# Eight of VectorE's code additions on ScalarE, eight rank evictions on VectorE, other one-hots, opening matmuls and a new step order

**Profile.** How to read it: one execution, slowest core, us unless ns; L and a number is a source line. 1 busy time by engine, 2 the same in 40 slices (tenths; PEclk the granted TensorE clock), 3 DMA queues, 4 the chain that set the end, 5 groups by cost and what they waited for, 6 DMA issues and landing times. The chain is left out here.

```text
span 221.8 us, 5066 instructions; the slowest of 8 cores (214.0 to 221.8 us)
## 1 busy us (share of the span) xinstructions
PE 169.6 (76%) x1988; PEld 135.5 (61%) x1988; DVE 178.8 (81%) x489; ACT 111.6 (50%) x219; POOL 55.8 (25%) x83
## 2 busy tenths in 40 slices
PE   0069999997998989888660599989976946787961
PEld 0037889885677979675330487978743725764750
DVE  1585388885773699899989999999999899999940
ACT  2135798105698963386562561535666752352220
POOL 0001026335620412320643003000160056001651
PEclk9999999999999999999996599999997995578555
DMA  4899992005448310310204790000000000000000
GB/s 119 259 318 328 328 267 86 3 34 208 185 115 284 95 50 3 123 65 3 102 19 182 195 270 16 4 0 4 3 18 0 3 1 24 3 0 0 24 24 15
DMA packets 10111, 20.96 MB, mean 95 GB/s; under 512 B 1891, under 2 KB 4579, under 8 KB 10084
## 3 DMA queue, kind: packets, MB, share of 16 engines
q1 hardware_dynamic: 7716, 14.59, 21.9%
q0 software_dynamic: 1792, 5.90, 6.8%
q10 hardware_dynamic: 576, 0.12, 0.3%
HBM read 14.71 MB, written 5.90 MB: 93 GB/s over the span
## 5 line engine op out<-in xcount | busy, mean ns | idle before, releaser
L791 PE MATMUL psG<-AT,HL 128*64 128x256 f16 (+5 forms) x768 | 39.9, 259 | 4.8 <-DVE AT L1300 2.8
L791 PEld LDWEIGHTS psG<-AT,HL 128*64 128x64 f16 x768 | 35.2, 111 | 8.6 <-DVE AT L1300 5.3
L686 PE MATMUL psT<-UM,NEIT 128*128 128x512 f16 (+3 forms) x128 | 22.4, 326 | 13.5 <-DVE NEIT L1232 13.0
L673 PE MATMUL psL<-H0A,AT 128*128 128x65 f32 x256 | 30.8, 276 | 0.3 <-DVE XC L1216 0.3
L673 PEld LDWEIGHTS psL<-H0A,AT 128*128 128x128 f32 x256 | 30.1, 194 | 0.8 <-issue 0.6
L1629 POOL DMA_INDIRECT out<-FR x16 | 17.3, 1080 | 48.1 <-DVE FR L1410 45.1
L686 PEld LDWEIGHTS psT<-UM,NEIT 128*128 128x128 f16 x128 | 12.6, 107 | 22.2 <-issue 15.9
L1273 DVE TENSOR_TENSOR VR<-psG,VR 128x512 f16<-128x512 f32 x32 | 21.3, 686 | 5.8 <-PE psG L722 5.6
L1300 DVE TENSOR_SCALAR AT<-POS 128x1024 f16<-128x1024 f16 (+9 forms) x46 | 23.6, 565 | 0.9 <-PE psG L791 0.8
L1600 POOL DMA_INDIRECT rows<-VR,IDX x16 | 16.8, 1049 | 26.8 <-DVE VR L1273 24.6
L986 ACT ACTIVATE POS<-psT 128x512 f16<-128x512 f16 x32 | 17.2, 602 | 11.1 <-PE psT L732 11.0
(11 more groups left out here) (153 smaller groups left out, 315.6 us busy)
## 6 DMA issues: line engine op xcount, KB each, us to landing
AT<-in_adjt SPq DMA_DIRECT2D x16, 512.0 KB, 12.1
RR<-rows SPq DMA_DIRECT2D x16, 256.0 KB, 3.8
FR<-rows SPq DMA_DIRECT2D x2, 528.0 KB, 6.6
X<-in_x SPq DMA_DIRECT2D x1, 512.0 KB, 6.2
rows<-VR,IDX POOLq DMA_INDIRECT x16, 2.9
out<-FR POOLq DMA_INDIRECT x16
CH<-in_ch SPq DMA_DIRECT2D x1, 128.0 KB, 14.2
CI<-in_ci SPq DMA_DIRECT2D x1, 96.0 KB
```

The source lines that it names most:

```text
L673: m = e.matmul(ps["L"][:, 65 * t:65 * t + 65], AT[:, slot(n), kk, t * P:t * P + P], H0A[:, T * b + 2 * kp + kk, :], start=(kp == kk == t = ...
L686: m = e.matmul(o[:, kk * P:COLS], half(t // 4)[:, at:at + P], UM[:, 0:COLS - kk * P], start=(kk == 0), stop=(kk == 3), skip_group_check=True)
L791: m = e.matmul(o[C * g:C * g + C, at:at + cols], HL[:, hl, b, k, :], OHB[:, n % 2, g, k * cols:k * cols + cols], start=(k == 0 and hl == 0 ...
```

**Timings so far.**

| | value |
|---|---|
| time, median of 3 (range) | 225.44 us (224.09 to 225.72) |
| profiled execution: its own time | 223.73 us |
| profiled execution: span of the slowest core / of all cores | 221.8 us / 214.0 to 221.8 us |
| TensorE busy | 169.6 us, 76% |
| VectorE busy | 178.8 us, 81%, 489 instructions |
| ScalarE busy | 111.6 us, 50% |
| GpSimd busy | 55.8 us, 25% |

**Computes.**

```python
h = relu(layernorm(x)); x = x + (adj / max(adj.sum(2), 1)) @ h
h = relu(layernorm(x))
neigh = (adj > 0) & ~eye
rank = cumsum(neigh) - neigh;  nb = neigh.sum(-1)
skip = where(nb > 10, (nb + 1) // 2, 1)
rem = neigh & (skip > 1) & (rank % skip == skip - 1) & mask
nd = where(rem | rem.T, 0, adj) > 0          # thinned neighbourhood
s = sort(where(nd[..., None], h[:, None], inf), axis=2)
agg = sum over tau in (.25, .5, .75) of w * (interpolated quantile tau of s, per channel)
out = relu((h + agg) @ W1 + b1) @ W2 + b2
x = x + out * mask
```

**Patch.**

- ScalarE takes eight of the 32 code additions: those of batch 1 for the upper 512 columns. TensorE first adds the ranks into the same PSUM bank with one more matmul, and ScalarE copies the bank to `VR`.
- VectorE takes eight of the 32 rank evictions: those of batch 0 for the lower 512 columns.
- The one-hots lie in the order tile, group, column. Pieces of more than two slots take one compare for both groups; the piece of two slots takes two compares with a number.
- `thin` has six small operations where it had eight. The overflow flags are reduced in one matmul and one ScalarE copy, and VectorE's `any` is gone.
- TensorE issues 32 matmuls of 384 columns, with results that nothing reads, ahead of its first step.
- `ORDER` is another one.

```diff
+DVE_RANKS = (0,)
...
 ORDER = (
-    "nAAWnAnADDDDDADMDAXUAAADDDDMTDBUDWDBRBAMAMDDDgTUDBBMAAMBBMAUBARUMWsNsMskSNsSNMsSDsDShsDssMAssDSDUsDs"
...
+    "AnAWnUADnADDADMDADDAAMDWDDTDMBADXDADBADRgBATMDDDBMMBABBUUBMMRkNsMSWSsSsNsNSSAMssDshsDsDsUssssSSADssD"
...
+        def by_vector(step):
+
+            return step[0] == "cum" and step[1] == 0 and step[3] in DVE_RANKS
+
+        def emptied(u):
+
+            first = [by_vector(s) for s in pl.t_steps[:u + 1]]
+            return (v_empty, sum(first)) if first[u] else (t_empty, u + 1 - sum(first))
+
...
+        def by_scalar(b, k, ch):
+
+            return b == 1 and ch == 1
+
+        def coded(b, k, ch):
+
+            own = by_scalar(b, k, ch)
+            done = sum(1 for s in steps[:steps.index(("sc", b, k, ch)) + 1] if s[0] == "sc" and by_scalar(*s[1:]) == own)
+            return (a_code if own else v_code), done
...
+                if by_scalar(b, k, ch):
+                    w.wait_ge(*emptied(t_use("cum", b, k, ch)))
+                    e.matmul(o[:, :], idh, VR[:, k, COLS * ch:COLS * ch + COLS], start=False, stop=False,
+                             skip_group_check=True)
                 e.matmul(o[:, :], idh, RM[:, k, COLS * ch:COLS * ch + COLS], start=False, stop=True,
                          skip_group_check=True).then_inc(p_sc, 1)
...
-            def flags(ch):
+            def flags():
 
                 w.wait_ge(o_flag, B)
-                o = t_free("flg", ch)
-                for j in range(4):
-                    for b in range(B):
-                        m = e.matmul(o[0:32, j * P:j * P + P], FLC[:, b, 4 * ch + j:4 * ch + j + 1].to_broadcast([P, 32]),
-                                     idh, start=(j == 0 and b == 0), stop=(j == 3 and b == 1), skip_group_check=True)
-                m.then_inc(t_full, 1)
+                w.wait_ge(v_pad, 1)
+                e.matmul(t_free("flg")[0:32, 0:B * T], UM[:, P:P + 32], FLC[:, :, :].rearrange("p b t -> p (b t)"),
+                         start=True, stop=True, skip_group_check=True).then_inc(t_full, 1)
...
                         for g in range(2):
+                            c0 = (2 * k + g) * cols
                             m = e.matmul(o[C * g:C * g + C, at:at + cols], HL[:, hl, b, k, :],
-                                         OHB[:, n % 2, g, k * cols:k * cols + cols], start=(k == 0 and hl == 0),
+                                         OHB[:, n % 2, c0:c0 + cols], start=(k == 0 and hl == 0),
                                          stop=(k == T - 1 and hl == 1), skip_group_check=True)
...
+            def keep_busy(times):
+
+                for _ in range(times):
+                    e.matmul(ps["S"][:, 0:COLS - P], UM[:, P:2 * P], UM[:, P:COLS], start=True, stop=True,
+                             skip_group_check=True)
+
+            w.wait_ge(v_pad, 1)
+            keep_busy(10)
+            w.wait_ge(v_nei, 1)
+            keep_busy(12)
+            w.wait_ge(d_x, 16)
+            keep_busy(10)
             w.wait_ge(d_um, 16)
-            w.wait_ge(v_pad, 1)
...
             def rank_distances(b, t):
 
+                w.wait_ge(*emptied(t_use("cum", b, t, 0)))
                 w.wait_ge(p_sc, 2 * T * b)
                 w.wait_ge(v_thin, 2 * b + t // 4 + 1)
                 e.activation(RM[:, t, :], VR[:, t, 0:N], ACT.Abs, bias=SK[:, 3, t:t + 1]).then_inc(a_abs, 1)
...
+            def codes(b, k, ch):
+
+                n = nth["sc", b, k, ch]
+                w.wait_ge(p_sc, n + 1)
+                e.activation(VR[:, k, COLS * ch:COLS * ch + COLS], ps[f"G{bank['G', 'sc', b, k, ch] % 2}"][:, :],
+                             ACT.Copy).then_inc(a_code, 1)
...
-            def flag_row(ch):
-                u = t_use("flg", ch)
+            def flagged():
+                u = t_use("flg")
                 w.wait_ge(t_full, u + 1)
-                e.activation(FLAG_ROW[0:1, 512 * ch:512 * ch + 512], t_bank(u)[0:1, :], ACT.Copy,
-                             accum_out=ANYS[0:1, ch:ch + 1]).then_inc(t_empty, 1)
+                e.activation(ANYS[0:1, :], t_bank(u)[0:1, 0:B * T], ACT.Copy, accum_out=ANY[0:1, :]).then_inc(t_empty, 1)
...
+            def ranked(b, t, ch):
+
+                u = t_use("cum", b, t, ch)
+                w.wait_ge(t_full, u + 1)
+                e.tensor_scalar(VR[:, t, COLS * ch:COLS * ch + COLS], t_bank(u), -UNMARK, None, ALU.add).then_inc(
+                    v_empty, 1)
...
-                e.tensor_scalar(sk, nb, 0.5, 0.25, ALU.mult, ALU.add).then_inc(v_in, own.up())
+                e.tensor_scalar(sk, nb, 0.5, 16777216.0, ALU.add, ALU.add).then_inc(v_in, own.up())
                 made_sk = own.n
                 e.scalar_tensor_tensor(out=cut, in0=nb, scalar=10.0, in1=nmk, op0=ALU.is_gt, op1=ALU.mult).then_inc(
                     v_in, own.up())
                 w.wait_ge(v_in, made_sk)
-                e.tensor_scalar(sk, sk, 8388608.0, None, ALU.add).then_inc(v_in, own.up())
-                w.wait_ge(v_in, own.n)
-                e.tensor_scalar(sk, sk, -8388608.0, None, ALU.add).then_inc(v_in, own.up())
-                w.wait_ge(v_in, own.n)
-                e.tensor_scalar(at, sk, 0.5, None, ALU.mult).then_inc(v_in, own.up())
-                e.tensor_scalar(mid, sk, -1.5, None, ALU.mult).then_inc(v_thin, 1)
+                e.tensor_scalar(at, sk, -16777216.0, 0.25, ALU.add, ALU.mult).then_inc(v_in, own.up())
+                e.tensor_scalar(mid, sk, -16777216.0, -0.75, ALU.add, ALU.mult).then_inc(v_thin, 1)
...
-                oh = OHB[:, n % 2, :, 0:T * cols].rearrange("p g (k c) -> p g k c", k=T)
+                oh = OHB[:, n % 2, 0:2 * T * cols].rearrange("p (k c) -> p k c", k=2 * T)
+                pos = POS[:, b].rearrange("p k g n -> p (k g) n")
                 at = 0
                 for blk, d0, nd, nn in CHUNKS[c][part]:
                     n0, _ = BLOCKS[blk]
-                    w.wait_ge(t_empty, filled(b, blk))
-                    if nd == 1:
-                        last = e.tensor_scalar(
-                            oh[:, :, :, at:at + nn], POS[:, b, :, :, n0:n0 + nn].rearrange("p k g n -> p g k n"),
-                            float(d0), None, ALU.is_equal)
+                    w.wait_ge(*filled(b, blk))
+                    if nd <= 2:
+                        for d in range(nd):
+                            last = e.tensor_scalar(oh[:, :, at + d * nn:at + d * nn + nn], pos[:, :, n0:n0 + nn],
+                                                   float(d0 + d), None, ALU.is_equal)
                     else:
                         i0 = IOTAS[d0]
                         w.wait_ge(d_last, LAST)
-                        for g in range(2):
-                            last = e.tensor_tensor(
-                                oh[:, g, :, at:at + nd * nn].rearrange("p k (d n) -> p k d n", n=nn),
-                                POS[:, b, :, g, n0:n0 + nn].unsqueeze(2).to_broadcast([P, T, nd, nn]),
-                                CI[:, i0:i0 + nd * nn].rearrange("p (d n) -> p d n", n=nn).unsqueeze(1).to_broadcast(
-                                    [P, T, nd, nn]), ALU.is_equal)
+                        last = e.tensor_tensor(
+                            oh[:, :, at:at + nd * nn].rearrange("p k (d n) -> p k d n", n=nn),
+                            pos[:, :, n0:n0 + nn].unsqueeze(2).to_broadcast([P, 2 * T, nd, nn]),
+                            CI[:, i0:i0 + nd * nn].rearrange("p (d n) -> p d n", n=nn).unsqueeze(1).to_broadcast(
+                                [P, 2 * T, nd, nn]), ALU.is_equal)
...
-            def any_flag():
-                w.wait_ge(t_empty, t_use("flg", 1) + 1)
-                e.tensor_tensor(ANY[0:1, :], ANYS[0:1, 0:1], ANYS[0:1, 1:2], ALU.add).then_inc(v_any, 1)
...
-                w.wait_ge(v_code, nth["sc", b, t, 1] + 1)
+                for sem_, count in sorted((coded(b, t, ch) for ch in range(2)), key=lambda c: c[1]):
+                    w.wait_ge(sem_, count)
...
```

More of the change, by code:

```diff
@@ L44 @@
 S_RING = 2
+DVE_RANKS = (0,)
 ORDER = (
-    "nAAWnAnADDDDDADMDAXUAAADDDDMTDBUDWDBRBAMAMDDDgTUDBBMAAMBBMAUBARUMWsNsMskSNsSNMsSDsDShsDssMAssDSDUsDs"
[L50 to L53, removed]
+    "AnAWnUADnADDADMDADDAAMDWDDTDMBADXDADBADRgBATMDDDBMMBABBUUBMMRkNsMSWSsSsNsNSSAMssDshsDsDsUssssSSADssD"
+    "DDTDDDlDSDUADDMDWRDBUFFMFdDBdBdMBdFgmFDTedBUUmmBHdUBUFmmdUBmeKUeKUmsktFsdKUFKMKdMMRvUsmNKdeKmsNdSdme"
+    "tNsmUmveLtLtsvSKsSSsSsLsKoKsshJstsststJtQQLtQtlZtZZJQttdtdtJttmZHttLSQdtpZmfemQmtZLmmdJtSedmLdZtQedK"
+    "ddLtQZKmtdpmQdtmKvYtKSedEmQtKtKVttKetvtKvQqpttoQqtOpKKYmtpQVEYQttepOQEOQtQpJQOJOtJtOOfGQJtJtEQEOOtqY"
+    "QOttQtYOtQttOQtOtqYttOtEtYEqtqqjEqqpqijqqpYpiii"
 )
@@ L178, in __init__ @@
         self.bank, self.uses = {}, Counter()
-        self.m_left, self.s_left, self.g_left = [], [], []
+        self.m_left, self.s_left, self.g_left, self.t_steps = [], [], [], []
     def do(self, kind, *args):
@@ L239, in coefficients @@
             add("o", "co", b)
-        for ch in range(2):
-            add("G", "flg", ch)
```

(88 more changed lines are left out.)

**After the run.** Change in run time: +4.9%.

The changed kernel takes 234.33 us (median of 4, 233.39 to 234.98) against 224.76 us for the kernel of before in the same session: 1.0486 times the time, 95% interval 1.0427 to 1.0544. It is slower by 4.9%; 219.4 us had been forecast. In some executions of any kernel here the cores of one die run a few per cent longer: the ratios leave those executions out, the medians and ranges have them in. The profiled execution took 234.57 us, and its slowest core, core 3, spans 232.7 us.

What follows compares the result with a forecast made beforehand. VectorE was taken to bound the kernel from 80 to 200 us. Savings of 5.5, 1.2 and 0.8 us made about 7.5 us, of which 6 reach the end: 225.4 - 6 = 219.4 us, range 213.5 to 226.

Steps and rivals of the forecast that it cites:

- Eight code additions taken from VectorE: Batch 1's code additions, in VectorE's saturated part: moving them to ScalarE, which has room, takes 5.5 us from VectorE.
- The one-hot compares and the shorter thin: On VectorE: merged compares save some 1.2 us in all, fewer small operations in batch 1's two thins 0.8 us.
- the rank evictions: Eight, 5.5 us of work, given to VectorE in batch 0's preparation: expected to cost nothing to 1 us.
- The opening matmuls: At the start, while TensorE is idle: given nothing, as the granted clock is 1.00 and first products wait for loads.
- The last 15 us: End of the kernel: stores by GpSimd after VectorE has ended, so not bound by VectorE; no gain counted.
- The new order: Whole kernel: called the unknown; with less VectorE work, the round trip of batch 1's rows through memory may become visible.
- a bound of the kernel: From 80 to 200 us VectorE, busy for 114.64 of 120 us, was said to bound the kernel.
- The way to the other side: Order and ScalarE's queued copies delay batch 1's scatter; VectorE lacks work some 8 us: 228 us; slower had chance 0.13.

**Why the prediction was wrong.**

The main cause of the slowdown is the new step order. Put alone on the kernel of before, with every instruction as it was, it gives 236.28 us against 225.06, 1.0494 times the time where the whole change gives 1.0486. One path through the runs adds up to the result:

| step | us | change |
|---|---|---|
| kernel of before | 225.0 | |
| + rank evictions, one-hots, thin, flags, opening matmuls (old order) | 227.3 | +2.3 |
| + the new order | 239.7 | +12.4 |
| + eight code additions as copies on ScalarE (the changed kernel) | 234.3 | -5.3 |

- *Eight code additions taken from VectorE are worth 5.5 us.* Right in size, 5.3 us, but only in the order that has a place for them. In the old order the same eight copies cost 3.0 us by the medians (230.3 against 227.3): ScalarE reached one of them 10 us after the one before, behind a Sign of 3.61 us, a count and the distances, and VectorE stood 6.2 us. ScalarE's share of 11.13 busy us in 20 was read as room; what counts is whether it is free at that moment.
- *The one-hot compares and the shorter thin save 2 us, and the rank evictions cost 0 to 1.* The single durations were as computed (a compare of 2048 elements took 1.218 us for two of 0.683), but all one-hot compares together fell from 32.5 to 31.8 us, 0.7 us less where 1.2 had been summed up. And all engine changes except the codes together cost 2.3 us in the old order (225.0 to 227.3 us; 95% interval of the ratio 1.0029 to 1.0204) instead of saving 1. With the rank evictions back on ScalarE in the changed kernel batch 0's last scatter came 2.5 us sooner and the end 0.8 us sooner, which the ranges don't resolve. Which of the others costs was not separated.
- *The opening matmuls give nothing, as the granted clock is 1.00 there already.* No gain is seen: without them the kernel took 236.25 us (233.97 to 243.23). But the reason was a misreading. In the trace before, the upper level is first recorded at 14.3 to 19.0 us, depending on the core; the page's 1.00 ahead of that stands where no level was recorded yet and where TensorE was idle until 11 us.
- *The last 15 us are stores by GpSimd after VectorE has ended.* Also misread: on the slowest core before, VectorE's last instruction ended at 217.5 of 221.8 us. The sum didn't use it.
- *The new order was called the unknown and put into the sum with 1.5 us at most, as the part of 7.5 us that does not reach the end.* This is the step that failed. The order costs 11.2 us on the old code and 12.4 us with the other changes. VectorE's work was expected to fall by 2 us net and fell by 2.3; its idle time rose by 9.8 us, from 35.3 to 45.1. Read from the profile before, VectorE was busy for 114.64 of the 120 us from 80 to 200 us; that was taken for a bound of the kernel, but it was a product of the order: after, VectorE was busy for 108.63 us of the same stretch and had more left to do behind it.
- *The way to the other side was named: batch 1's scatter held back, VectorE out of work, 228 us, chance 0.13.* That the scatter comes late and VectorE runs idle is seen (last scatter 8.4 us later, VectorE 9.8 us more idle), the loss of 9.6 us is more than three times the 2.6 us given to it, and its blame on ScalarE's copies is wrong: in the new order they shorten the time.

Where the order costs is shown in two halves. With the old order up to batch 1's last scatter and the new one behind it the kernel takes 229.97 us: 5.6 us are lost in the tail. There VectorE waits for coefficient rows and for weights from TensorE, 4.4 us that are not among its waits before. In the changed kernel the output and weight products of the last blocks stand one behind another on TensorE, which holds 17.5 of 21.3 us of the final chain at the lower clock of 1.2 GHz, with VectorE busy for 20.34 of the last 33 us. How much of the tail's loss is that clock was not separated; it averaged 0.58 there before and 0.50 after. With the new order from batch 0's last scatter on the kernel takes 234.99 us: by the medians 5.0 us more come from the middle, between the last scatters of batch 0 and batch 1, where batch 1's last scatter is 10 us late. In the opening 1.3 us more appear by the medians (236.28 us), which the runs don't resolve.

The traces narrow the middle down (medians of the cores, the kernel of before against the new order alone). Batch 1's last removed neighbours are found at 83.8 us where it was 74.3, and its first turn (TensorE turning these neighbours into codes) starts at 85.3 us where it was 74.4. From there to the last code added it is 39.7 us against 40.0, so the whole delay of the last scatter is there by the first turn. Two places of the order stand out. VectorE's step that takes the products of batch 1's first half now stands ahead of the last of these products (`RDBUFFM` where it was `MWR`), and VectorE stands there for 5.0 us (4.1 to 9.2), with the removed neighbours behind it. And the last three product steps of batch 1 stand behind its first two turn steps, which wait for all its removed neighbours: they start at 87.7 us where it was 65.7. No run put either place back alone, so what each costs stays open.

The guess that batch 0's gathers alone hold batch 1's products back did not hold: with 25 steps of batch 0's one-hots, gathers and compares put behind batch 1's last product, that product ended at 92.3 us instead of 93.3, since the two turns still stood ahead of it, and the kernel took 254.73 us.

**What to carry to other kernels.**

Where the engines follow one static order, a change of the order is a change of its own size, not an error term: have it as a run of its own, on the old code, before any engine's relief is counted. A saturated engine is saturated under its present order; ask which transfer or product feeds it at each stage, and whether the new order brings that as early. Work moved to an engine with free time is worth its full duration only where the queue is free at that moment: the same eight copies gave 5.3 us in one order and by the medians cost 3.0 in the other. In a static order, look for each step whether what it waits for stands ahead of it on the other engine.

**What the runs showed of the hardware.**

The opening matmuls raise the granted clock early and don't hold it. In the profiled execution after, TensorE was granted its upper level (2.4 GHz) from 4.6 to 11.3 us on, depending on the core, and from 14.3 to 19.0 us on before. But on five of the eight cores it fell again to the lower (1.2 GHz) for 3.4 to 10.2 us at 16.5 to 18.5 us, and before, no core fell until 111 us. Gaps in TensorE's work go with most of these falls: from 10 to 18 us it was busy for 2.80 us on core 3, which fell, and for 5.18 on core 0, which didn't; but core 1 fell with 6.29. Nor are the opening matmuls needed for it: with the new order alone and no such matmuls, two cores fell at 17.5 and 17.7 us, for 10.2 us each. The Trainium skill, "TensorE: Matmul & The Clock Gate", section "What's actually happening", says that this clock is set by how busy the array has recently been; cores 3 and 0 agree with that, core 1 doesn't show it. The slowest core after was one of the five:

```profile
core 2: 227.2 us, clock 0.866
core 3: 232.7 us, clock 0.840
...
core 5: 221.9 us, clock 0.883
```

Core 3 fell at 18.2 us and again at 62.6 us, and spans 7.0 us more than the median core (225.7 us), where the slowest before was 3.3 us above its median (218.5 us). So 7.2 of the 10.9 us that the slowest core lost are those of the median core, and 3.7 are a wider spread. Core 5, the fastest after, is also one of the five, so that an early fall alone doesn't make a core slow. A fall between 50 and 110 us goes with a slow core: before, no core had one, and after, core 3 alone. In the changed kernel without the opening matmuls, four cores were at the lower level for 10.2 to 13.7 us of that stretch and span 231.3 to 232.2 us, the other four for 3.4 us or not at all, and span 223.6 to 226.6. Which of the two brings the other is not shown.
